# Eight attention scores inside the second layer's last product, values projected ahead of queries, last keys moved on chip

**Profiler page.** One profiled execution on the slowest core, in us unless ns is written; L12 is line 12 of the kernel. 1 busy time (PEld: TensorE's weight loads), 2 busy tenths in 40 slices (PEclk: granted clock), 3 DMA queues, 4 the chain that ended last, 5 costly groups with the idle time before them and its releaser, 6 DMA issues. The chain is left out here.

```text
span 1773.6 us, 39765 instructions
## 1 busy us (share of the span) xinstructions
PE 1708.7 (96%) x14748; PEld 1115.0 (63%) x14748; DVE 1240.5 (70%) x2429; ACT 964.5 (54%) x1481; POOL 901.7 (51%) x855
## 2 busy tenths in 40 slices
PE   7999999999998999999999999999999999999996
PEld 3444444444444677777777877777778787544442
DVE  4777775322125989999999999999999999301322
ACT  0110111010012899999999999999999999311101
POOL 0211111111113756778878789788788886540211
PEclk9999999999999999999999999999999999999998
DMA  9866766799996766667666666676676665897991
GB/s 380 308 223 247 257 252 248 255 305 366 346 359 182 214 191 204 198 178 210 185 197 203 197 196 198 192 209 186 196 204 197 185 210 150 329 388 269 330 328 56
DMA packets 134220, 422.58 MB, mean 238 GB/s; under 512 B 15777, under 2 KB 66209, under 8 KB 109473
## 3 DMA queue, kind: packets, MB, share of 16 engines
q1 hardware_dynamic: 117504, 388.62, 66.8%
q10 hardware_dynamic: 13824, 22.75, 3.5%
q0 software_dynamic: 2720, 8.92, 1.9%
HBM read 350.23 MB, written 69.99 MB: 237 GB/s over the span
## 5 line engine op out<-in xcount | busy, mean ns | idle before, releaser
L995 ACT ACTIVATE arena<-arena,small 128x2048 f32<-128x2048 f32 x256 | 515.0, 2013 | 0.3 <-DVE small L1299 0.3
L761 PE MATMUL bank<-ident,arena 128*128 128x128 f32 x3340 | 456.9, 276 | 16.4 <-ACT arena L1006 11.7
L761 PEld LDWEIGHTS bank<-ident,arena 128*128 128x128 f32 x3340 | 380.2, 141 | 99.2 <-ACT arena L1006 28.7
L612 PE MATMUL bank<-arena,stat_s 128*128 128x512 f32 x1008 | 439.1, 592 | 2.1 <-issue 1.2
L1006 ACT ACTIVATE arena<-bank 128x512 f32<-128x512 f32 x649 | 359.9, 605 | 68.8 <-PE bank L761 67.7
L721 PE MATMUL bank<-k,parts 128*128 128x512 f32 x1024 | 367.6, 441 | 15.0 <-DVE small L1299 13.0
L612 PEld LDWEIGHTS bank<-arena,stat_s 128*128 128x128 f32 x1008 | 189.2, 190 | 226.8 <-issue 225.4
L612 PE MATMUL bank<-arena,stat_x 128*128 128x512 f32 x512 | 231.0, 604 | 9.6 <-DMA arena<-adj_cols 7.4
L782 PE MATMUL bank<-arena,stat_x 128*32 128x128 f32 x6680 | 223.8, 276 | 0.7
L782 PEld LDWEIGHTS bank<-arena,stat_x 128*32 128x32 f32 x6680 | 170.1, 109 | 71.0 <-issue 57.9
L721 PEld LDWEIGHTS bank<-k,parts 128*128 128x128 f32 x1024 | 155.6, 191 | 39.6 <-DVE small L1299 28.4
(11 more groups left out here) (158 smaller groups left out, 1560.8 us busy)
## 6 DMA issues: line engine op xcount, KB each, us to landing
arena<-adj_cols SPq DMA_DIRECT2D x190, 1024.0 KB, 6.7
group_dram<-stat_s SPq DMA_DIRECT2D x63, 768.0 KB, 4.1
stat_s<-group_dram SPq DMA_DIRECT2D x252, 192.0 KB, 3.8
arena<-adj SPq DMA_DIRECT2D x64, 512.0 KB, 5.2
stat_s<-adj SPq DMA_DIRECT2D x64, 512.0 KB, 5.1
parts<-q_dram SPq DMA_DIRECT2D x128, 64.0 KB, 4.1
k<-k_dram POOLq DMA_DIRECT2D x28, 256.0 KB, 9.3
x_dram<-arena ACTq DMA_DIRECT2D x16, 256.0 KB, 3.8
```

The costliest lines, as they stand in the source:

```text
L612: mm_ = pe.matmul(bank[:, to, :], stat[:, jt, :], ring[:, s, j, :], start=(jt == 0), stop=(jt == TILES - 1))
L761: last = pe.transpose(bank[:, b_, h * P:(h + 1) * P], cols[:, st % SETS, h, u * P:(u + 1) * P], ident[:, :])
L995: act.activation(cols[:, s_, h, :], cols[:, s_, h, :], ACT.Exp, bias=shift[:, t % 2, 1, i:i + 1], scale=-1.0, accum_out=blocksum[:, t % 2, ...
```

**Timings so far.**

| what | value |
|---|---|
| time, median of three | 1777.43 us (1775.89 to 1779.27) |
| profiled execution | 1775.26 us, span 1773.6 us |
| TensorE matmul busy | 1708.7 us, 96% of the span |
| VectorE busy | 1240.5 us, 70% |
| ScalarE busy | 964.5 us, 54% |
| GpSimd busy | 901.7 us, 51% |
| TensorE busy in 560 to 570, 570 to 580, 580 to 590, 590 to 600 us | 6.14, 6.70, 9.49, 7.76 us |
| granted TensorE clock there (share of full speed) | 0.66, 0.83, 0.83, 1.00 |

**Task.**

```python
# layer 2: graph convolution
a_hat = adj + eye(n);  d = rsqrt(sum(a_hat, 1))
x = layernorm(x + (d[:, None] * a_hat * d[None, :]) @ (x @ weight) + bias)
# layer 3: attention, 4 heads of 32, masked where adj == 0
q = (x @ Wq + bq).reshape(n, H, C)
k = (x @ Wk + bk).reshape(n, H, C)
v = (x @ Wv + bv).reshape(n, H, C)
attn = einsum('nhc,mhc->hnm', q, k) / sqrt(C)
e = where(adj == 0, 0, exp(attn - rowmax))
out = einsum('hnm,mhc->hnc', e / sum(e), v)
x_r = x @ Ws + bs                      # "root"
beta = sigmoid(concat([out, x_r, out - x_r]) @ Wb)
x = layernorm(x + beta * x_r + (1 - beta) * out)
```

**Patch.** Scores 0 to 6 are computed inside the last product of the second layer, after its slots 3 to 5 and amid its slots 4 to 7, and score 7 just after it; these eight all use one pair of PSUM banks (2 and 3), since the product uses bank 1. VectorE's masks 0 to 6 go around the next to last chunk's projections, and the first four exponents go around ScalarE's copy of the last aggregate. The projection of values and root comes ahead of that of queries in every chunk. GpSimd's biases come earlier and in another order of buffers. The last chunk's keys no longer go through DRAM: SyncE moves the high parts and GpSimd the low parts from `k_parts` into `k4`, eight transfers each. The copies of units 4 and 5, which write where `k_parts` was, wait for these transfers.

```diff
-FIRST_LEAD = 10
-FIRST_SCORES = {2: (10,), 4: (11,), 8: (12, 13), 10: (14, 15), 12: (16, 17), 14: (18, 19), 16: (20, 21)}
+EARLY = 8
+FIRST_LEAD = 12
+FIRST_SCORES = {8: (12, 13), 10: (14, 15), 12: (16, 17), 14: (18, 19), 16: (20, 21)}
...
+def is_early(c, m, h):
+    return isinstance(c, int) and (c * COLS + m) * H + h < EARLY
+def score_bank(c, m, h):
+    return 2 if is_early(c, m, h) else 2 * (h % 2)
+def bias_buffer(g):
+    return g if g < 2 else (g - 2) % 4
...
+FIRST_KEYS = 2 * BLOCK // CHUNK
...
# SyncE
-            sp.wait_ge(gcn_q_out, 32 * (CHUNKS - 2))
+            sp.wait_ge(gcn_q_out, 32)
             load_queries(0, 0, True)
-            sp.wait_ge(ring_multiplied, 2 * CHUNKS * SLOTS)
+            sp.wait_ge(ring_multiplied, (2 * CHUNKS - 1) * SLOTS + 2)
             load_mask(0, 1)
...
-            sp.wait_ge(gcn_dve, CV(last, "k_lo"))
-            for i in range(2):
-                sp.dma_start(k4_dram[last, i, :, :, :].rearrange("h c n -> (h c) n"),
-                             k_parts[:, i, :].bitcast(F32)).then_inc(gcn_k_out, 16)
-            sp.wait_ge(gcn_k_out, 32 * CHUNKS)
-            for g in range(4):
-                sp.dma_start(k4[g * C:(g + 1) * C, :, last * CHUNK:CHUNKS * CHUNK].bitcast(F32),
-                             k4_dram[last, g % 2, :, :, :].rearrange("h c n -> c h n")).then_inc(gcn_k4_last_in, 16)
+            for h in range(H):
+                for g in (0, 2):
+                    sp.dma_start(k4[g * C:(g + 1) * C, h, last * CHUNK:CHUNKS * CHUNK].bitcast(F32),
+                                 k_parts[h * C:(h + 1) * C, 0, :].bitcast(F32)).then_inc(gcn_k4_last_in, 16)
...
# TensorE
                 pe.matmul(bank[:, 4, :], wk, x2_new_t, start=True, stop=True).then_inc(gcn_pe, 1)
-                pe.matmul(bank[:, 7, :], wq, x2_new_t, start=True, stop=True).then_inc(gcn_pe, 1)
-                if between:
-                    between()
                 for t in range(TPC):
                     ...
                 last.then_inc(gcn_pe, 1)
+                if between:
+                    between()
+                pe.matmul(bank[:, 7, :], wq, x2_new_t, start=True, stop=True).then_inc(gcn_pe, 1)
...
-                if not (fresh and m == 0 and h < 2):
+                if is_early(c, m, h):
+                    if m + h > 0:
+                        pe.wait_ge(masked_ready, m * H + h)
+                else:
                     pe.wait_ge(masked_ready, (c * COLS + m) * H + h - 1)
...
+            hooks = gcn_hooks(CHUNKS - 2)
+            hooks[3] = [lambda: pe.wait_ge(gcn_k4_in, 64 * FIRST_KEYS), first_score(0)]
+            hooks[4] = [first_score(2)]
+            hooks[5] = hooks[5] + [first_score(4)]
+            product(1, CHUNKS - 1, hooks, to=1, amid={4: [first_score(1)], 5: [first_score(3)], 6: [first_score(5)],
+                                                      7: [first_score(6)]})
             turn_agg(CHUNKS - 1)
-            pe.wait_ge(gcn_k4_in, 64 * LAST_BLOCK_CHUNK)
-            for i in range(H):
-                scores(0, 0, i, True)
+            first_score(7)()
+            pe.wait_ge(gcn_k4_late_in, 64 * (LAST_BLOCK_CHUNK - FIRST_KEYS))
+            first_score(8)()
+            first_score(9)()
             turn_x2(CHUNKS - 1)
-            scores(0, 1, 0, True)
-            project(CHUNKS - 1, lambda: scores(0, 1, 1, True))
-            for i in range(H + 2, FIRST_LEAD):
-                scores(0, i // H, i % H, True)
+            project(CHUNKS - 1, first_score(10))
+            first_score(11)()
...
# ScalarE: the last chunk has ahead=range(2), between=range(2, H)
+                for i in ahead:
+                    exponent(0, 0, i)
                 act.wait_ge(ring_multiplied, (CHUNKS + c + 1) * SLOTS)
                 act.activation(agg1_t, bank[:, from_bank, :], ACT.Copy).then_inc(gcn_act, 1)
                 if not first:
                     store_projections(c - 1)
                     store_root(c - 1)
+                for i in between:
+                    exponent(0, 0, i)
...
# units 4 and 5 of the first chunk, on ScalarE and on VectorE
-                    act.wait_ge(gcn_k_out, 32 * CHUNKS)
+                    act.wait_ge(gcn_k4_last_in, 32 * H)
+                    act.wait_ge(gcn_k4_rest_in, 32 * H)
...
# VectorE
+            gcn_sum(CHUNKS - 2)
+            gcn_norm(CHUNKS - 2)
+            dve.wait_ge(bias_dve, 6)
+            first_masks(0, 1, 2, 3, 4, 5)
+            gcn_projections(CHUNKS - 2)
+            first_masks(6)
             gcn_sum(CHUNKS - 1)
+            first_masks(7)
+            gcn_norm(CHUNKS - 1)
             dve.wait_ge(ring_multiplied, 2 * CHUNKS * SLOTS)
-            dve.wait_ge(bias_dve, 6)
-            for i in range(2):
-                mask(0, 0, i, True)
-            gcn_norm(CHUNKS - 1)
-            ...
+            first_masks(8, 9)
+            gcn_projections(CHUNKS - 1, lambda: first_masks(10))
+            first_masks(11)
...
# GpSimd
+            add_bias(CHUNKS - 3)
+            gcn_rsqrt(CHUNKS - 3)
+            load_k4(CHUNKS - 4, gcn_k4_late_in)
+            add_bias(CHUNKS - 2)
             mask_bias(0, 0, True)
+            gcn_rsqrt(CHUNKS - 2)
+            load_k4(CHUNKS - 3, gcn_k4_late_in)
+            mask_bias(0, 1, True)
+            mask_bias(0, 2, True)
             add_bias(CHUNKS - 1)
             gcn_rsqrt(CHUNKS - 1)
-            mask_bias(0, 1, True)
             load_k4(CHUNKS - 2, gcn_k4_sixth_in)
+            mask_bias(0, 3, True)
+            pool.wait_ge(gcn_dve, CV(CHUNKS - 1, "k_lo"))
+            for h in range(H):
+                for g in (1, 3):
+                    pool.dma_start(k4[g * C:(g + 1) * C, h, (CHUNKS - 1) * CHUNK:CHUNKS * CHUNK].bitcast(F32),
+                                   k_parts[h * C:(h + 1) * C, 1, :].bitcast(F32)).then_inc(gcn_k4_rest_in, 16)
             pool.wait_ge(gcn_dve, CV(CHUNKS - 1, "root"))
-            mask_bias(0, 2, True)
-            for m in range(3, BIAS_LEAD):
+            for m in range(4, BIAS_LEAD):
                 mask_bias(0, m, True)
```

More of the change, by code:

```diff
@@ L357, in build_program @@
         gcn_k_out, gcn_q_out = sem("gcn_k_out"), sem("gcn_q_out")
-        gcn_k4_in, gcn_k4_sixth_in, gcn_k4_last_in = sem("gcn_k4_in"), sem("gcn_k4_sixth_in"), sem("gcn_k4_last_in")
-        CP = Steps("turned", "x2_turned", "k", "q", "vs")
+        gcn_k4_in, gcn_k4_late_in = sem("gcn_k4_in"), sem("gcn_k4_late_in")
+        gcn_k4_sixth_in, gcn_k4_last_in = sem("gcn_k4_sixth_in"), sem("gcn_k4_last_in")
+        gcn_k4_rest_in = sem("gcn_k4_rest_in")
+        CP = Steps("turned", "x2_turned", "k", "vs", "q")
         CA = Steps("agg", "x2_t", "k_hi", "q_hi")
-        CV = Steps("self", "dinv", "y", "bn6", "bn", "x2", "k_lo", "q_lo", "v", "root")
+        CV = Steps("self", "dinv", "y", "bn6", "bn", "x2", "k_lo", "v", "root", "q_lo")
         CG = Steps("x1_bias", "eps", "rstd")
@@ L601, in turn4, with product @@
                 return last
-            def product(layer, c, hooks, to=0, slots=range(SLOTS), skipped=0):
+            def product(layer, c, hooks, to=0, slots=range(SLOTS), skipped=0, amid={}):
                 stat = stat_x if layer == 0 else stat_s
@@ L613, in product @@
                                         stop=(jt == TILES - 1))
+                        if j == 1:
+                            for hook in amid.get(s, ()):
+                                hook()
                     mm_.then_inc(ring_multiplied, 1)
@@ L704, in _ @@
                     product(1, 2 * pair + k, gcn_hooks(2 * pair + k - 1), to=to)
-            product(1, CHUNKS - 1, gcn_hooks(CHUNKS - 2), to=1)
             def scores(c, m, h, fresh):
@@ L712, in scores @@
                     pe.wait_ge(gcn_k4_sixth_in, 64)
-                    pe.wait_ge(gcn_k4_last_in, 64)
+                    pe.wait_ge(gcn_k4_last_in, 32 * H)
+                    pe.wait_ge(gcn_k4_rest_in, 32 * H)
                 if b == 0 and h == 0:
                     pe.wait_ge(q4_landed[t % 2], 64 * (2 * c + t // 2 + 1))
-                if not (fresh and m == 0 and h < 2):
+                if is_early(c, m, h):
+                    if m + h > 0:
+                        pe.wait_ge(masked_ready, m * H + h)
+                else:
                     pe.wait_ge(masked_ready, (c * COLS + m) * H + h - 1)
-                u = 2 * (h % 2)
+                u = score_bank(c, m, h)
                 for i in range(BLOCK // CHUNK):
@@ L835, in attention, with first_score @@
                         attend(c, a, first)
+            def first_score(i):
+                return lambda: scores(0, i // H, i % H, True)
+            hooks = gcn_hooks(CHUNKS - 2)
[4 more added lines that the diff above has]
+                                                      7: [first_score(6)]})
             turn_agg(CHUNKS - 1)
-            pe.wait_ge(gcn_k4_in, 64 * LAST_BLOCK_CHUNK)
-            for i in range(H):
-                scores(0, 0, i, True)
+            first_score(7)()
```

(58 more changed lines are left out.)

**Estimate beforehand.** The passage from the second layer's last product into attention was taken as the bound, VectorE's masks then pacing TensorE. Terms summed to 2.4 us saved, perhaps half a us more by the clock: 1774.9 us, 8 in 10 between 1770.8 and 1778.3.

**Outcome.** Change in run time: -0.17%.

The changed kernel takes 1772.97 us (median of 22 runs, 1769.55 to 1776.75), the kernel before 1776.20 us (22 runs beside them, 1771.44 to 1780.36). The ratio is 0.9983, with a 95% interval from 0.9975 to 0.9991. That is 0.0017 x 1776.2 = 3.0 us saved; 2.5 us were forecast, from 1777.43 us, the median of three runs. Twelve more runs of it gave 0.9985 (0.9976 to 0.9993).

A forecast was written before the change was run, and what follows sets the result against it.

The forecast's parts named there:

- the band of 0.2%: Whole kernel: a time within 0.2% of the kernel before, chance 0.51; faster by more 0.36, slower 0.13.
- Seven scores in the product: Second layer's last product: scores 0 to 6 at about 0.58 us each end it some 4.1 us later, at 562.6 us.
- The way to the slower side: Product waits for each mask, GpSimd's eight issues take twice as long: mask 12 at 591 us, kernel 1780 us; slower 0.13.
- Two exponents delay the last aggregate's copy: ScalarE after the last product: two exponents ahead of the last aggregate's copy delay it by about 1 us.
- The other term of this step: Last chunk's chain: normalise no longer queues behind two masks, about 0.7 us won.
- The keys' low part 4.4 us later: Last chunk's chain: the keys' low part, finished at 572.0 us before, is finished at about 576.4 us.
- attention's units 2.5 us earlier: Start of attention: needing only the root after the low part, it starts at about 578 us instead of 580.5 us.
- root was to be done 1.4 us after the low part: End of the last chunk's chain: attention needs only the root, 1.4 us after the keys' low part.
- The half us that the forecast hoped for from the clock: Beyond the summed 2.4 us saved, perhaps half a us more by the clock.
- Mask 12 2.4 us earlier: VectorE's mask 12 follows the keys' landing by about 2.2 us, at 586 us against 588.4 us.
- The keys landed as forecast: Last keys on chip: GpSimd issues eight transfers in 4.6 us, about 3 us to land, there at 584 us.
- What is won before 600 us stays: From 600 us on TensorE is the bound, so time saved before that should remain at the kernel's end.

**Why the prediction held, and which of its steps did not.**

Two executions of each kernel were traced, called the first and the second trace. The reference copy is ScalarE's copy of the second layer's seventh aggregate, at 526.73 and 524.91 us in the two traces before and at 524.64 and 526.55 us in the two after. Distances are counted from it.

**The time.** Forecast 1774.9 us, 2.5 us saved, between 1770.8 and 1778.3 us; measured 1772.97 us, 3.0 us saved by the ratio 0.9983 (0.9975 to 0.9991), inside the band of 0.2% that had been given the chance 0.51. The sum came out with the right sign and nearly the right size, but one of its steps failed, a term of another was too small, and a shorter way from the units to mask 12 made up for them. So the nearness of 2.5 and 3.0 us is in part luck.

**The main cause.** The last chunk's keys reach their place by transfers within the chip (2.6 to 2.8 us to land) instead of a store (6.0 us) and a load behind it (4.9 us), and with eight scores taken out of the passage VectorE and TensorE are ready to use them. With the store and load put back and all else as changed, the kernel took 1776.37 us, ratio 1.0006 (0.9995 to 1.0016), where the changed kernel had 1772.60 us and 0.9985 on the same occasion. TensorE then stood idle 2.64 us before the first score that needs those keys. The transfers on chip are thus necessary for the saving. They are not shown to be enough: on the kernel before, alone, they gave 0.9991 (0.9979 to 1.0003), and there the keys lay ready 5.7 us before the score that reads them, which was held by the exponents and scores that come after the product. How the 3.0 us divide between the keys and the scores stays open: the interval of the keys alone holds 1 and overlaps that of both together, while the rest of the change, without the keys on chip, saved nothing.

**Seven scores in the product cost about 4.1 us, and the bank pair does not stall it.** Right. The product ended 35.7 us after the reference copy instead of 31.8 us, 4.0 us later by the unrounded places, and one score waited for its bank, 0.33 and 0.66 us in the two traces. The way to the slower side, in which each score waits for a mask and GpSimd's issues take twice as long, did not come about: GpSimd's eight issues took 4.0 us, where 4.6 us were counted from four in 2.28 us.

**Two exponents delay the last aggregate's copy by about 1 us.** The term was too small: 2.1 us, copy at 562.50 us against a product done at 560.4 us. The other term of this step, 0.7 us won because normalise no longer queues behind two masks, held: from the start of VectorE's aggregation of mean and variance to normalise it took 2.00 us instead of 2.66 us. The first term left out what the new order of projections does to ScalarE. The queries' high part comes last, a table load of 1.28 us stands behind it, and only then come the exponents. With the queries projected first again the copy came 1.8 us sooner, 0.4 us behind the product. The Trainium skill, "ScalarE: Activation LUTs", section "What ACT_TABLE_LOAD costs", gives about 1283 ns for such a load. The trace agrees, with 1.28 us.

**The keys' low part 4.4 us later, attention's units 2.5 us earlier.** This is the step that failed. The low part came 5.5 us later in the first traces and 5.6 us in the second (50.8 and 51.4 against 45.2 and 45.9), and the units started at 54.4 and 54.7 us after the reference copy, where they had started at 53.8 and 55.4 us: no earlier. Beside the late copy, the wait that was left out is that for the values: root was to be done 1.4 us after the low part, and it was done 3.2 us after it, since VectorE waited 1.94 us for the eight value products. These took 3.62 us at a granted clock of 0.50 in the first trace; before they had taken 1.89 us at 1.00. The granted clock after the change was 0.69 in 560 to 570 us, where TensorE was busy 3.93 us, and 0.63 in the 10 us behind (0.66 and 0.83 before, with TensorE busy 6.14 us in the first of them). That the emptier stretch kept the clock down is likely but not shown. The half us that the forecast hoped for from the clock did not come either: over 560 to 600 us the granted clock was 0.79 and 0.83 on average in the two traces after, and 0.83 in both before.

**Mask 12 2.4 us earlier, with part of the units' earlier start given back, as the copies of units 4 and 5 wait for the transfers.** Right in size by the means only, and by another way. Mask 12 started 60.4 and 60.9 us after the reference copy, against 61.7 and 64.1 us, which is 2.3 us earlier by the means but 1.3 us in the first pair, of which the trace before was the one that the forecast was made from. The keys landed as forecast, at about 57.9 us after the reference copy against 57.3 us. It is not an earlier start of the units that did this but what follows them: two masks fewer between the units, and keys that landed in time. From the start of the units to mask 12 it took 6.1 us in both traces, instead of 7.9 and 8.7 us; from the low part to mask 12 it took 9.7 us instead of 16.5 us. The copies of units 4 and 5 do wait for the transfers: 0.92 us in the changed kernel's second trace, and 1.99 us with all four exponents put after the aggregate's copy.

**What is won before 600 us stays.** In the pair of first traces it did not: the second exponent of the block weights came 103.1 us after the reference copy against 102.0 us, and 1.3 us of the 2.4 us lost since mask 12 are 48 products of the second group of attend steps, which took 2.79 us instead of 1.52 us (granted clock 0.57 in 594 to 598 us). In the second pair it did, 102.2 against 104.4 us, and the medians of two sets of runs of the changed kernel, 34 in all, show that a saving is left at the end of the kernel.

**What to carry to other kernels.**

When a producer's last piece goes to its consumer through DRAM, count the store and the load as two landings one behind the other, and ask first whether anything would use the data sooner: here the direct transfer alone left the keys lying 5.7 us, and a saving clear of noise was measured only with the work ahead of their first use moved as well. When work is moved under a busy product, look at each engine's program order there; a reorder that helps one engine can put another's (here ScalarE's queries and its table load) ahead of the chain that matters. Where the kernel before moves by 2.4 us between two traces of its own, a change of 3 us needs a fixed point in the trace, more than one trace of each side, and the medians of many runs for its size.

**What the hardware showed that was not expected.**

- The same eight 64 KB transfers within the chip took 2.8 us to land in the changed kernel and 5.4 us in the kernel before with only that part changed. In the 5 us in which most were issued the DMA share was 0.79 in the first and 1.03 in the second (575 to 580 us). The 256 KB store of keys landed in 6.0 us before the change and in 2.5 us in the changed kernel with the keys by DRAM. In both pairs GpSimd's load of the chunk before, 1 MB in four parts, is nearer ahead of the slow one: its issue ended 1.0 us before the slow store's began and 3.8 us before the fast one's, and 0.8 us before the slow transfers and 2.9 us before the fast ones. That this load slowed them is likely but not shown. The Trainium skill, "DMA: Bandwidth & Descriptors", section "Latency and other measured facts", says that a transfer's fixed cost shrinks with a lighter load on the DRAM. The store agrees in direction, 6.0 us where 251 GB/s were moved (572 to 578 us) and 2.5 us where 227 GB/s were (575 to 578 us), but no run here tells the DRAM's load from that of the DMA engines, and the transfers within the chip do not end in DRAM.
- Half clock fell differently in two traces of one program. From 590 to 600 us the changed kernel's first trace shows TensorE 7.91 us busy at a granted clock of 0.83 (1.00 up to 594 us, 0.57 from there to 598 us), and its second trace 7.66 us busy at 1.00. Half clock is 1.2 GHz, full clock 2.4 GHz. The two traces of the kernel before differ by 0.83 and 0.76 in 580 to 590 us, and mask 12 lies 2.4 us apart in them; whether the clock alone moved it is open.
